# One program block, less small work on VectorE, and a rebuilt preparation in an audio tower with a scan and 64 experts

## The diff under test

The three blocks become one (`whole`); buffers of the experts lie over those of the tower, and waits on semaphores take the place of the barriers between blocks. The weights of the tower are transposed right after the convolution, and sequences 0 and 1 are normalised at once from own banks. In the scan, products and sums of the small stages move from VectorE to ScalarE or GpSimd: the series and `delta`, the last product of each reciprocal root, `x_lo`, the low part of the combination weights, the maximum's subtraction and the sum of the exponentials. `hs` and `hc` have three buffers instead of four. The split weights of expert groups 0 and 1 are made by ScalarE and GpSimd during the scan. The last sequence's tail is done between the experts of the first pass, by the table `TAIL`.

```diff
-            front(nc, kept, hT, ident, ones_ln, x, tok_w, tok_b, gamma, beta, ...)
-            tower(nc, hT, ident, ones_ln, x_hi, x_lo, comb, weights, tower_in)
-        experts(nc, hT, ident, x_hi, x_lo, comb, (stage, b1_T, b2_in), experts_in, w1, w2, out)
+        whole(nc, hT, ident, ones_ln, x_hi, x_lo, comb, consts, early, setup, dt_row, tower_in,
+              (stage, b1_T, b2_in), experts_in, w1, w2, out, (x, tok_w, tok_b, gamma, beta, loads))
...
+        DT_LATER, SILU_AT = 8, 3
+        DEEP, HC_DEEP, CAST_AHEAD, AHEAD, LAG = 4, 3, 2, 2, 2
...
-        def rsqrt_vector(dve, i, b, var, rs):
+        def rsqrt_vector(dve, i, b, var):
             dve.wait_ge(ev[f"r0_squared{i}"], done(b))
-            dve.scalar_tensor_tensor(out=newton[:], in0=var, scalar=EPS, in1=r0sq[i][:],
+            dve.wait_ge(ev[f"rs{i}_ready"], done(b - 1))
+            dve.scalar_tensor_tensor(out=step[i][:], in0=var, scalar=EPS, in1=r0sq[i][:],
                                      op0=ALU.add, op1=ALU.mult).then_inc(ev[f"vr_ready{i}"], 1)
-            dve.wait_ge(ev[f"vr_ready{i}"], done(b))
-            dve.scalar_tensor_tensor(out=rs[:], in0=newton[:], scalar=-3.0, in1=r0[i][:],
-                                     op0=ALU.add, op1=ALU.mult).then_inc(ev[f"rs{i}_ready"], 1)
+        def newton_step(act, i, b):
+            act.wait_ge(ev[f"vr_ready{i}"], done(b))
+            act.activation(step[i][:], step[i][:], ACT.Identity, scale=-0.5, bias=root_at[:]).then_inc(ev[f"step_ready{i}"], 1)
+        def make_root(eng, i, b, free, at):          # eng is GpSimd
+            eng.wait_ge(ev[f"step_ready{i}"], done(b))
+            eng.wait_ge(ev[free], at)
+            eng.tensor_tensor(rs[i][:], step[i][:], r0[i][:], ALU.mult).then_inc(ev[f"rs{i}_ready"], 1)
...
+                last.then_inc(ev["dtsq_ready"], 1)
+                act.wait_ge(ev["dtsq_ready"], done(b))
+                for i in range(2):
+                    last = act.activation(dt_quad[i][:], dt_quad[i][:], ACT.Identity, scale=LIFT[i], bias=lift[i][:])
                 last.then_inc(ev["dtquad_ready"], 1)
...
-                    dve.scalar_tensor_tensor(out=dt_quad[i][:], in0=dt_quad[i][:], scalar=FACTORS[i][1], in1=before[:],
-                                             op0=ALU.add, op1=ALU.mult).then_inc(ev["series_done"], 1)
...
-                dve.scalar_tensor_tensor(out=delta[q][:], in0=dt_quad[1][:], scalar=LEADING, in1=dt_pos[:],
-                                         op0=ALU.mult, op1=ALU.add).then_inc(ev["delta_ready"], 1)
+        def make_series(eng, b, i):                  # eng is GpSimd in the pipeline
...
+            eng.tensor_tensor(dt_q0[:], dt_q0[:], (dt_s, dt_quad[1])[i][:], ALU.mult).then_inc(ev["series_done"], 1)
+        def make_delta(eng, b):
...
+            eng.tensor_tensor(delta[b % 2][:], dt_q0[:], dt_pos[:], ALU.add).then_inc(ev["delta_ready"], 1)
...
+        def early_scalar(act, b, at):
+            if hit(at, "early_high") and b < EARLY * SPLITS:
...
+                split_high(act, b // SPLITS, b % SPLITS // 2, b % 2)
+                act.wait_ge(split_hi[0], b + 1)
+                act.activation(stage[b % 2][:], stage[b % 2][:], ACT.Copy, scale=WSCALE).then_inc(early_scaled, 1)
+        def early_gpsimd(pool, b, at):
+            if hit(at, "early_low") and b < EARLY * SPLITS:
...
+                pool.tensor_tensor(split_part(1, grp, layer, i), staged(layer, i), split_part(0, grp, layer, i), ALU.subtract
+                                   ).then_inc(early_lo, 1)
...
-            dve.wait_ge(ev["hc_ready"], done(n - DEEP))
+            dve.wait_ge(ev["hc_ready"], done(n - HC_DEEP))
...
             if hit(at, "rsqrt2_scalar", when):
+                if when is TAIL:
+                    act.preload_act_table_set("natural_log_exp_and_others")
                 rsqrt_scalar(act, 2, b, post[:, 0:T])
+                if when is TAIL:
+                    act.preload_act_table_set("gelu_and_others")
...
-                dve.tensor_tensor(lg[:], logits, over_experts(top[:]), ALU.subtract).then_inc(ev["lg_ready"], 1)
...
-                dve.tensor_reduce(ssum[:], ex[:], AX.X, ALU.add).then_inc(ev["ssum_ready"], 1)
...
-                dve.tensor_scalar(srec[:], wrec[:], -1.0, None, ALU.mult).then_inc(ev["nsrec_ready"], 1)
+                dve.scalar_tensor_tensor(out=srec[:], in0=wrec[:], scalar=-2.0, in1=wrec[:], op0=ALU.mult, op1=ALU.add
+                                         ).then_inc(ev["nsrec_ready"], 1)
...
+            if hit(at, "x_low", when):               # in post_gpsimd
+                pool.wait_ge(ev["xhi_ready"], done(b))
+                pool.tensor_tensor(tokens(x_lo, b), xn3[:], tokens(x_hi, b), ALU.subtract).then_inc(ev["xlo_ready"], 1)
+            if hit(at, "cw_low", when):
+                pool.wait_ge(ev["cw_hi_ready"], done(b))
+                pool.tensor_tensor(cw[:, :, 1, :], cw[:, :, 0, :], cw_hi[:], ALU.subtract).then_inc(ev["cw_ready"], 1)
...
-                for at in range(FIRST_DT + 2 * NS):
-                    in_alone(eng, 0, at)
-                    dt_alone(eng, 0, at - FIRST_DT)
-                    in_alone(eng, 1, at - SECOND_IN)
+        def first_silu_x(act, b):
+            for h in range(HALVES):
+                act.wait_ge(ev["xin_ready"], done(2 * b + h))
+                last = act.activation(xc[b][:, h, :], first_x[b][h][:, 0:T], ACT.Silu, bias=vec[:, 0, h:h + 1])
+            last.then_inc(ev["xc_ready"], 1)
...
                 down(pe, b, grp, j, tail and j == GROUP - 1)
+                if first:
+                    post_tensor(pe, SEQS - 1, GROUP * grp + j, TAIL)
...
+            for b in range(2):                       # TensorE, right after the transposes of the weights
+                pe.wait_ge(normed, b + 1)
+                pe.matmul(first_mean[b][:, 0:T], ones_ln[:], tokens(hT, b), start=True, stop=True).then_inc(ev["mean1"], 1)
+            for b, sq in enumerate((sq1[:], sq_b)):
+                pe.wait_ge(ev["sq1_ready"], done(b))
+                pe.matmul(first_mean[b][:, 0:T], ones_ln[:], sq, start=True, stop=True).then_inc(ev["var1"], 1)
```

More of the change, by code:

```diff
@@ L232, in _ @@
[L232 to L271, removed]
@@ L1051, in _ @@
-            for h in range(HALVES):
-                last = pe.transpose(post[:, h * P:(h + 1) * P], out_rows[:, h * P:(h + 1) * P], ident[:])
-            last.then_inc(out_flipped, 1)
-            pe.wait_ge(out_copied, 1)
-            for h in range(HALVES):
-                last = pe.matmul(post[:, 2 * P:2 * P + 1], out_T[:, h, :], vec[:, 4, h:h + 1], start=(h == 0), stop=(h == 1))
-            last.then_inc(bias_summed, 1)
-            pe.wait_ge(in_copied, 1)
-            pe.wait_ge(rw_ready, 1)
@@ L1209, in down @@
             for h in range(HALVES):
-                w_h, w_l = (weight(w, 1, grp, j, h) for w in (w_hi, w_lo))
+                w_h, w_l = (weight(part, 1, grp, j, h) for part in range(2))
                 pe.matmul(y[:, 0:WIDE], w_h, m_hi[j % BUFS][:, h, :], start=False, stop=False)
@@ L1353, in gpsimd_group, with passes @@
                     low(pool, EXPERTS * b + GROUP * grp + j, j)
+                if first:
+                    post_gpsimd(pool, SEQS - 1, GROUP * grp + j, TAIL)
         def sequence(eng, group, b, first=False, end=False, between=None):
+            if first:
+                for grp in range(GROUPS):
+                    group(eng, b, grp, grp % 2, first, grp == GROUPS - 1, end, between)
+                return
             for u in range(2):
                 group(eng, b, u, u, first, False, end, between)
-            with eng.Fori(1, GROUPS // 2 - 1) as pair:
+            with eng.Fori(1, GROUPS // 2 - 1) as two_groups:
                 for u in range(2):
-                    group(eng, b, 2 * pair + u, u, first, False, end)
+                    group(eng, b, 2 * two_groups + u, u, first, False, end)
             for u in range(2):
                 group(eng, b, GROUPS - 2 + u, u, first, u == 1, end)
+        def passes(eng, group, between=None):
+            sequence(eng, group, 0, first=True)
+            with eng.Fori(1, PASSES - 1) as b:
+                sequence(eng, group, b, between=between and (lambda: between(b - 1)))
+            sequence(eng, group, PASSES - 1, end=True, between=between and (lambda: between(PASSES - 2)))
+        x_rows = x.rearrange("b t d -> (b t) d")
+        X_GROUPS, W_GROUPS = -(-ROW_TILES // 4), -(-TAPS // 4)
+        LOAD_TILES = [(0, 4), (4, 12), (12, ROW_TILES - 1)]
         block = ctx.enter_context(nc.Block())
@@ L1369, in _ @@
         def _(sp):
-            sp.sem_inc(stored, BIAS)
-            def load(g, layer, i):
-                sp.wait_ge(split_lo, SPLITS * g + 2 * layer + i - 1)
-                sp.dma_start(*weight_load(stage, w1, w2, g, layer, i)).then_inc(stage_in[i], 16)
-            for i in range(2):
-                load(0, 1, i)
-            with sp.Fori(1, GROUPS) as g:
-                for layer in range(LAYERS):
```

(142 more changed lines are left out.)

1083 lines of the change are left out of this document (570 added, 513 removed), and 12 rows, old and new, of tables (TAIL, WHEN).

## The computation

```python
def reference(x, ...):                       # x [8, 375, 128]
    # 1. five-tap convolution, batch norm over all 8*371 tokens, ReLU
    y = conv(x, W) + b                       # [8, 371, 128]
    y = (y - mean) * (gamma * rsqrt(var + eps)) + beta
    h = relu(y)
    # 2. selective scan, residual
    x_in, z = split(in_proj(layernorm(h)))   # 256 + 256
    xc = silu(depthwise_conv3(x_in) + conv_b)
    delta, B, C = split(x_proj(xc))          # 1, 16, 16
    delta = softplus(delta @ dt_w.T + dt_b)
    # per token: s = exp(delta*A) * s + delta*xc*B ; y = sum(s * C), 16 states x 256 channels
    y = layernorm((y + xc * D) * silu(z)) * ln_g + ln_b
    h = h + out_proj(y)
    # 3. experts: all 64 computed, 42 of 64 weighted per token, residual
    xt = layernorm(h)
    probs = softmax(xt @ router_w + router_b)
    comb = softmax over the top 42 probs, zero elsewhere
    out = sum_e comb_e * (gelu(xt @ w1_e + b1_e) @ w2_e + b2_e)
    return h + out
```

## Baseline

| point in the trace | us |
|---|---|
| first and last batch statistics of the convolution | 29.7, 39.1 |
| weights of the tower being prepared, after the barrier | 50.5 |
| first scan of a state starts | 105.1 |
| last scan of a state ends | 585.4 |
| combination weights of sequence 7 done | 629.7 |
| first up matmul of the experts | 637.7 |
| first pass added up (`o_T`) | 834.4 |
| one later pass, from `turned` to `turned` | 163.8 |

### One profiled run, no edit

How to read it: one execution, slowest core, us unless ns; L and a number is a source line. 1 busy time by engine, 2 the same in 40 slices (tenths; PEclk the granted TensorE clock), 3 DMA queues, 4 the chain that set the end, 5 groups by cost and what they waited for, 6 DMA issues and landing times.

```text
span 1659.4 us, 22580 instructions
## 1 busy us (share of the span) xinstructions
PE 1442.8 (87%) x6057; PEld 699.0 (42%) x6057; DVE 1130.0 (68%) x1306; ACT 1200.4 (72%) x1783; POOL 884.9 (53%) x490
## 2 busy tenths in 40 slices
PE   7467778778776654898999999999999999999997
PEld 4224434434433322343444444444444444444443
DVE  1259999999999936998855555555555555555554
ACT  2375665665663315898888888888888888888886
POOL 0025654654654502656656656555566656665664
PEclk9669998998998957999999999999999999999999
DMA  3012211211211202222100000000000000000000
GB/s 86 0 42 56 60 47 42 60 47 42 58 49 43 51 1 76 89 89 88 39 7 1 0 2 6 0 0 1 6 0 0 1 6 0 0 1 7 1 0 7
DMA packets 39560, 46.12 MB, mean 28 GB/s; under 512 B 5836, under 2 KB 37310, under 8 KB 39486
## 3 DMA queue, kind: packets, MB, share of 16 engines
q1 hardware_dynamic: 39486, 45.30, 10.0%
HBM read 43.57 MB, written 1.71 MB: 27 GB/s over the span
## 4 chain that ended last, share of the span: by engine, by line
PE 52%; issue 5%; POOL 4%; ACT 1%; POOLq 0%; DVE 0%; ACTq 0%
PE y L1211 9%; PE y L1212 9%; PE y L1213 9%; PE up L1201 9%; PE up L1203 9%; PE up L1202 9%; POOL m_lo L1325 4%; PE cast L1193 1%; ACT m_hi L1270 0%; PE turned L1227 0%; ACT m L1264 0%; POOLq L1122 0%; ACT w_hi L1301 0%; POOL sel L1413 0%; PE y L1220 0%
## 5 line engine op out<-in xcount | busy, mean ns | idle before, releaser
L1325 POOL TENSOR_TENSOR m_lo<-m,m_hi 128x990 f16<-128x990 f32 x288 | 612.1, 2127 | 403.9 <-ACT m_hi L1270 402.6
L1319 DVE TENSOR_TENSOR m<-m,cast 128x990 f32<-128x990 f32 x384 | 455.0, 1185 | 360.7 <-ACT m L1264 360.5
L1264 ACT ACTIVATE m<-up,b_T 128x495 f32<-128x495 f32 x768 | 496.0, 674 | 134.2 <-PE up L1203 133.6
L1270 ACT CAST m_hi<-m 128x990 f16<-128x990 f32 x384 | 387.4, 1009 | 1.4 <-DVE m L1319 0.6
L782 POOL TENSOR_TENSOR hc<-hs,cs 128x742 f32<-128x742 f32 x128 | 206.9, 1628 | 189.5 <-DVE hs L770 189.5
L1211 PE MATMUL y<-m_hi,w_hi 128*128 128x495 f16 x768 | 288.0, 375 | 22.7 <-POOL m_lo L1325 20.7
L1213 PE MATMUL y<-m_hi,w_lo 128*128 128x495 f16 x768 | 287.8, 375 | 0.0
L1201 PE MATMUL up<-x_hi,w_hi 128*128 (+1 forms) x768 | 287.8, 375 | 0.0
L1202 PE MATMUL up<-x_lo,w_hi 128*128 (+1 forms) x768 | 287.4, 374 | 0.0
L1203 PE MATMUL up<-x_hi,w_lo 128*128 (+1 forms) x768 | 287.2, 374 | 0.0
L1212 PE MATMUL y<-m_lo,w_hi 128*128 128x495 f16 x768 | 287.1, 374 | 0.0
(11 more groups left out here) (204 smaller groups left out, 1114.4 us busy)
## 6 DMA issues: line engine op xcount, KB each, us to landing
cs<-c_rows SPq DMA_DIRECT2D x128, 185.5 KB, 3.0
stage<-in_L_ffn_w_dram SPq DMA_DIRECT2D x32, 512.0 KB, 3.8
out_dram<-o_rows SPq DMA_DIRECT2D x6, 192.0 KB
rows<-in_x_dram SPq DMA_DIRECT2D x1, 704.0 KB, 8.4
rows<-in_x_dram SPq DMA_DIRECT2D x1, 512.0 KB, 6.7
wrow<-in_L_tok_W_dram SPq DMA_DIRECT2D x1, 320.0 KB, 3.1
out_dram<-o_rows SPq DMA_DIRECT2D x5, 55.5 KB
rows<-in_x_dram SPq DMA_DIRECT2D x1, 256.0 KB, 3.5
```

Of the source, the lines that this page charges most:

```text
L1264: act.activation(m[j % BUFS][:, h, :], up_bank[j % 2][h][:, 0:WIDE], ACT.Gelu, scale=1 / (XSCALE * WSCALE), bias=b1_T[:, bass.ds(BLOCKS * ...
L1270: act.copy(m_hi[j % BUFS][:], m[j % BUFS][:]).then_inc(hi_ready, 1)
L1319: dve.tensor_tensor(m[j % BUFS][:], m[j % BUFS][:], cast[u][:, 0:WIDE].unsqueeze(1).broadcast_to([P, HALVES, WIDE]), ALU.mult).then_inc(m_ ...
L1325: eng.tensor_tensor(m_lo[j % BUFS][:], m[j % BUFS][:], m_hi[j % BUFS][:], ALU.subtract).then_inc(lo_ready[LO_ON[j]], 1)
```

## A guess before measuring

It took a dependent chain to bound the opening, VectorE the scan, and mostly idle engines to mark the gap before the experts. 1661 - 21 - 45 - 42 = 1553 us, range 1515 to 1588.

## On the chip

The kernel now needs 3.6% less time.

The changed kernel took 1602.51 us, the median of 4 runs (1600.86 to 1603.34), against 1661.39 us before. The ratio is 0.9642, 95% interval 0.9628 to 0.9656: 3.6% faster, about half of the gain that was forecast, and 14.5 us above the upper end of the range. The profiled execution has a span of 1600.7 us, 58.7 us under the 1659.4 us of before.

The account below looks back on a forecast made before the run.

Parts of the forecast that it names:

- 21 us for this: Before the first scan: a shorter chain of dependent steps brings it near 84 us instead of 105, 21 us less.
- 45 for the scan: In the scan: VectorE, the bound at 325 of 349 us, sheds work over 7.5 sequences, 45 us less.
- 42 for the end of the tower with the first expert pass: Last scan through first expert pass: mostly idle 52 us before the first expert matmul; tail moves inside the pass, 42 us less.
- 6 of the 7.7 us: In the scan: VectorE loses about 7.7 of 62 us per sequence, of which 6 were counted as gain.
- The sum of the forecast: Whole kernel: 1661 less 21 for the opening, 45 for the scan and 42 for the end gives 1553 us.
- the pass 7 us longer: First expert pass: stays near 197 us plus 7, with the last sequence's tail and six table loads of 1.28 us inside.
- The forecast's way to a slower kernel: GpSimd bounds the scan, 75 us per sequence, 100 more; tail stretches first pass by 50; 1690 us; chance of slower 0.03.

## Looking back

### Why the direction was right and the size wrong

**The main cause of the gain is the opening, and close behind it the end of the tower.** The first scan starts at 78.0 us instead of 105.1, which is 27.1 of the 58.7 us by which the span fell. The forecast was 21 us for this, 45 for the scan and 42 for the end of the tower with the first expert pass. From the last sum of states (where `yb` of the last sequence starts) to the first pass added up, 26.4 us were saved, and in the scan up to this sum only 6.0; the later passes took 0.8 us more. So the direction was right by the opening and the end, and the size was wrong by the scan and the tail. With the weight preparation alone put back behind the rectification of all eight sequences, the first scan started at 86.6 us and the kernel took 1609.6 us against 1602.5. So that overlap is 7 to 8.6 us of the 27. Of the rest the traces show two pieces: the barrier with its gap, 5.7 us without work on VectorE before, and the steps of the first sequence. From the normalised input of sequence 0 to the first step on its B and C (`rest`) it took 19.5 us before (64.8 to 84.3) and 9.8 us after (50.1 to 60.0). That this comes from SiLU reading straight from the banks is argued from the code. These two were not undone singly, and some 3 us are left unplaced.

**The step that failed first: in the scan, 45 us were forecast and 16.8 came, 6.0 if it is measured to the last sum of states.** The count was that VectorE bounds the scan, so that 6 of the 7.7 us taken off it per sequence would show. Its busy time fell by only 4.9 us in a steady sequence (58.5 to 53.6), because two products that stayed grew by 2.2 us together (0.36 to 1.73 and 0.65 to 1.53 us): they now meet a running GpSimd product, and in the rows read they last until just after it ends. And its idle time rose by 4.0 us, in waits for TensorE. A steady sequence went from 62.3 to 61.5 us, the mean of six from 62.2 to 60.3. GpSimd's load was forecast rightly (35 to 47 us), and it was called close to VectorE's; what was missed is that an engine at 76% of its time can lengthen the sequence when others stand in their fixed order behind its single products. With two of GpSimd's products cut to 8 columns, which took 3.1 us per sequence off it and nothing off VectorE, the mean sequence took 58.2 us and the kernel 1588.9: that shows GpSimd's new work as a cause. It is not the only bound: with the two series products and delta back on VectorE, GpSimd was relieved by some 4 us and VectorE loaded with 3.5, and the kernel took 1611.5 us. So moving them was right, but it brought 9 us and not the 21 of VectorE's busy time (six sequences of 3.5 us). Neither engine's busy time alone gives the length of a sequence.

**How the load acts** is read from the traces and not undone by a run of its own. TensorE, in its fixed order, now stands 1.5 to 1.7 us for GpSimd's normalised tokens (`xn`) before the logits, 8.0 us from 140 to 530 us of the trace against 3.0 before, and then runs at the lower clock: four sums of 2.7 us instead of 1.4. Its granted clock in a steady sequence was 0.86 against 0.92 before. In the run with GpSimd relieved this stop is gone and the clock was 0.94. A stop of 2.5 us before the transposes of the combination weights is there in all three, so it explains no difference. The Trainium skill, "TensorE: Matmul & The Clock Gate", Part 1, describes this gate, with 1.2 GHz for an array that was idle and 2.4 GHz for a busy one; the durations agree with the two levels. The clock is not the whole account: with the three products back on VectorE this stop was gone too and the clock was 0.90 to 0.98 in four steady sequences, yet they took 60.1 to 64.5 us. That the order itself counts is shown: with those transposes moved one step later, and no work added, TensorE stood 3.7 us at the next instruction, its stops at these places grew by 9.1 us in all, and the kernel took 1611.6 us, 9.1 more. The sum of the forecast had no term for TensorE in the scan.

**The scan's first and last sequences.** Sequence 0 takes 4.6 us longer from the first scan to its sum than before (62.5 against 57.9), as VectorE waits 6.0 us for GpSimd's `dx` (delta times x) of sequence 1. At the end 10.1 of the scan's 16.8 us are only displaced. From the sum of sequence 6 to the last scan's end it took 49.3 us before and 39.2 after, but from there to the last sum 5.5 and 16.2: the router steps of sequence 6 now run until 547.1, behind the last scan, which ends at 541.6, and TensorE's first expert matmuls follow before the last sums.

**The second step that failed: from the last scan through the first expert pass, 42 us were forecast and 15.7 came.** The steps that finish the last sequence (its tail) were taken as almost absorbed between the experts: the pass 7 us longer, and 3 us to its start. The first weighting does come 40.6 us sooner after the last scan (15.1 against 55.7 us), but the pass from there takes 218.3 us instead of 193.3. With the tail left out the kernel took 1564.3 us, 38.3 us less, of which 36.4 lie in the first 20 experts: that is what the tail costs between the experts. Done alone ahead of them it costs 49.0 us (1613.2 against 1564.3). So interleaving is worth 10.7 us. Without the tail the first 20 experts take 51.7 us against 60.1 before; these 8.4 us fit the two weight groups split early, which no run undid alone. Of the tail's cost, ScalarE's table loads are 9.3 us in these experts: without them the kernel took 1592.4 us. The forecast had six of them inside its 7 us; there are eight, and they lengthen the stretch by nearly their whole time. The other 27 us of the tail's cost were not taken apart.

**The forecast's way to a slower kernel** had GpSimd stall VectorE and TensorE at each step, and the tail stretch the pass. Both mechanisms were there, at a fraction of the size that would have turned the sign: the sequence did not grow to 75 us, and the pass grew by 25 us, not 50.

### What to carry to other kernels

Work moved from a full engine to one with room can be worth less than its busy time: here 3.5 us per sequence off VectorE brought 1.6. Count for each moved instruction which engine stands behind its result, and add these stops, not only the busy sums. A dependent chain put between independent work is not free; here 38 of 49 us stayed, and the changes of ScalarE's table set inside it were paid nearly whole. What shortened the start of this pipeline, before its engines were full, came through to the end: 8.6 us at the first scan were 7 to 8.4 at the end. When a stage is measured by its last instruction, look whether work was moved behind that instruction; here 10 of 17 us were.

### What the runs showed of the hardware

An instruction form that seems slow may only be the one that meets a wait. VectorE's 3-column scaling fell from 1.24 to 0.55 us with another form, and the product behind it rose from 0.36 to 1.73 us. In the rows read, the scaling before and the product after each ended with a GpSimd product or 0.2 us behind it.

A change of the table set cost 1.28 us and little more: the next activation started 0.02 us after the load, and leaving eight loads out shortened the first 20 experts by 9.3 us, 1.16 us each. The Trainium skill, "ScalarE: Activation LUTs", section "What ACT_TABLE_LOAD costs", has 1283 ns for the load, which this trace repeats, and a drain of 1380 ns with each switch, which it does not show.
